# Perceiver block: row-centred Wo, W2, b2 and x+bo, layer-norm scale applied behind the projections, reordered last chunks and a shorter gating chain

## The chip, the core and the metric

The kernel runs on 1 core of one Trainium2 chip. The metric is device time in microseconds (us): the median of 3 runs before the change is 346.46 (346.03 to 347.64). The engines are TensorE (PE, matmuls; its weight loads are shown as PEld), VectorE (DVE), ScalarE (ACT), GpSimd (POOL) and SyncE (SP, which issues the transfers here). They run side by side and wait for each other through semaphores.

## The reference, cut to what matters

```python
x = x + xattn(layernorm(x), ctx, ctx)     # 128 queries, 12544 keys, 16 heads of 16, softmax; ... @ Wo.T + bo
x = x + attn(layernorm(x))                # kqv = x @ W1 + b1; causal mask, no softmax; ... @ W2 + b2
x = x + ffn(layernorm(x))                 # top-1 of 8 experts, capacity 16 tokens, 256 -> 1024 -> 256, relu

def layernorm(x): return (x - mean(x)) / sqrt(var(x) + 1e-5)
def attn(x):
    k, q, v = heads(split(x @ W1 + b1))
    return merge(where(tril, q @ k.T, 0.0) @ v) @ W2 + b2
def ffn(x):
    gates = softmax(x @ wg); idx = argmax(gates)
    loc = cumsum(one_hot(idx), 0) - 1     # place in the expert's queue; dropped from the 16th on
    return gate * (relu(x_e @ w1[e]) @ w2[e])
```

There are 128 tokens of 256 features, so a token is a partition and x is one 128x256 tile.

## The kernel before, in words

**The stream.** The 12544 context rows come in 49 chunks (`NCH`) of 256. `pe_pass` runs over them. A chunk needs keys (`pe_keys`, L407) and values (`pe_values`, L423), which PE works out two and one chunks ahead, then four scores (`pe_scores`, L444; 8 products of 128x128 each), an exponential of each on ACT (`act_weights`, L582, 128x1024 elements), and four weighted products (`pe_weighted`, L459), which accumulate into the banks `o_ps`. Scores i = 0, 1 belong to the first half of the chunk's keys and i = 2, 3 to the second. The weighted products of i = 2, 3 run one chunk later. Scores need a free bank `s_ps`, so they wait for the exponential of two scores earlier; the exponential waits for the weighted product that last read its weights tile. DVE splits the keys (`dve_keys`, L619) and copies the values (`dve_values`, L628) for each chunk, SP spreads the split keys with three transfers per chunk (`stack_high`, `stack_low`, L307). The first 9 and the last 8 chunks are written out, the others are a loop. Behind the first chunks SP also loads the weights of what follows: nine transfers on one semaphore, `rows` (`weight_loads`, L323 to L329).

**The attended rows.** After the last chunk DVE and ACT copy `o_ps` to SBUF, PE transposes it (`pe_attended`, L723), DVE sums it and sets two flags (L887 to L894) which say whether the exponentials stayed finite, then divides by the softmax's denominators (`dve_attended`, L711, L713); PE transposes that and multiplies by Wo (`pe_wo`, L730, L735). Every engine reads the flag (`if_overflowed`, L746) and jumps over a general version of the stream that only runs if the first one overflowed. PE reads a second flag, `fine`, and goes on with `rest`.

**The rest.** x1 = product + x + bo (L924). Layer norm: DVE takes the moments (L753, L755), POOL the reciprocal root (`pool_rstd`, L380, L382), DVE the normed rows (`dve_normed`, L759), PE transposes them (`pe_turn`, L771) and DVE copies the transpose out (`dve_turned`, L764). PE then forms queries and keys (L1049), scores (L1072), values (`pe_values_part`, L1056 for the bias row, L1057) and the mean over wg's rows (L1078); DVE masks the scores (L943), and PE multiplies by the values (L1086) and by W2 (L1091). x2 = product + x1 + b2 (L956). Its transpose times a centred wg gives the logits (L1100). A chain of short DVE steps (L965 to L985) finds the expert, the place in its queue (one product with a triangle, L1104) and the dispatch matrix; L1110 gathers the tokens, L1126 and L1145 are the experts' two layers, L1171 puts the rows back and L1011 adds x2. SP loads the second layers' weights (8 MB) once the attended rows are there (L801).

**The order around the change.** It is written out by hand, per engine, as the code stands; each engine runs its own list in order. `pe_idle(n)` (L780) issues n products of 128x512 bf16 whose result nobody reads; they stand where PE waits: 6 behind Wo, 10 at the head of `rest`, 8 behind W2, 3 and 4 in the gating.

## Time and profile before

| | |
|---|---|
| median of 3 runs | 346.46 us (346.03 to 347.64) |
| the profiled execution, its own time | 345.69 us |
| its span (first to last instruction) | 343.6 us |
| time around the span | 2.09 us |
| mean granted TensorE clock | 0.995 of full speed |
| busy: PE, ACT, DVE, POOL | 329.0, 249.2, 90.5, 63.2 us |
| a chunk of the stream in the steady state | 5.70 us (scores at 34.30 and at 40.00 us in the chain) |
| end of the stream's last product | 295.43 us |

A row of the profile names the line of the kernel, the engine, the operation, and output<-inputs. A time in brackets at a row's end is how long the engine sat idle before it, and what ended that. The chain is the work that ended last, followed back from the last instruction: what stands in it sets the end. An fp32 product shows as two records (x4 is two products).

### The profile page before, as it was taken

To read this page: it belongs to the slowest core of one execution; us is meant where nothing else is said; L and a number is where in the kernel's file an instruction comes from. 1 tells how busy PE (TensorE), PEld (TensorE's weight loads), DVE (VectorE), ACT (ScalarE), POOL (GpSimd) and SP (SyncE) were. 2 spreads that over 40 slices of the span, in tenths; PEclk is the share of its full clock that TensorE was granted. 3 is DMA by queue.
4 is the path that set the end of the run, shared out by engine and by line. 5 is a ranking of instruction groups with operands and counts; after the bars stand their busy time and mean duration, and the time that the engine had idled before them with its cause. 6 is when DMAs were issued, how large, how long until landed. Compare 5 with 4: busy or idle time off the path is not lost.

```text
span 343.6 us, 14563 instructions
## 1 busy us (share of the span) xinstructions
PE 329.0 (96%) x6287; PEld 262.1 (76%) x6287; DVE 90.5 (26%) x165; ACT 249.2 (73%) x313; POOL 63.2 (18%) x72
## 2 busy tenths in 40 slices
PE   8699999999999999999999999999999998798895
PEld 4478888888888888888888888888888886555352
DVE  5722121213121313121212121212222221344421
ACT  3498888888889897988888888888888888200120
POOL 6212121212121212121222212121212110010000
PEclk9999999999999999999999999999999999989999
DMA  7449534337463363553633735437333411199200
GB/s 260 137 126 275 158 97 138 112 116 245 121 236 116 114 237 120 168 184 108 243 108 122 229 123 178 175 105 247 104 124 110 125 49 50 22 418 423 122 2 17
DMA packets 32721, 52.93 MB, mean 154 GB/s; under 512 B 3888, under 2 KB 23600, under 8 KB 30640
## 3 DMA queue, kind: packets, MB, share of 16 engines
q1 hardware_dynamic: 32544, 52.33, 45.3%
q8 instruction: 24, 0.39, 0.5%
q10 hardware_dynamic: 144, 0.13, 0.1%
q14 instruction: 9, 0.07, 0.1%
HBM read 33.05 MB, written 0.13 MB: 97 GB/s over the span
## 4 chain that ended last, share of the span: by engine, by line
PE 93%; DVE 3%; ACT 2%; issue 1%; POOL 0%; DVEq 0%; ACTq 0%; POOLq 0%
PE o_ps L459 26%; PE k_ps L407 20%; PE v_ps L423 18%; PE s_ps L444 16%; PE s_ps L1126 2%; PE o_ps L780 2%; PE o_ps L502 2%; ACT weights_f L582 1%; PE k_ps L1145 1%; PE v_ps L1145 1%; PE k_ps L735 1%; PE s_ps L1072 1%; PE s_ps L1171 0%; PE v_ps L1057 0%; DVE chunk_max L636 0%
## 5 line engine op out<-in xcount | busy, mean ns | idle before, releaser
L582 ACT ACTIVATE weights_f<-s_ps 128x1024 f32<-128x1024 f32 x196 | 189.7, 1021 | 40.1 <-PE s_ps L444 40.0
L374 POOL TENSOR_TENSOR ctx_lo<-ctx_f,ctx_hi 128x512 f16<-128x512 f32 x49 | 56.7, 1158 | 216.3 <-ACT ctx_hi L558 216.3
L459 PE MATMUL o_ps<-weights_f,v_st 128*17 128x128 f32 x3136 | 95.1, 273 | 0.0
L619 DVE SCALAR_TENSOR_TENSOR k_lo<-k_ps,k_hi 128x512 f16<-128x512 f32 x49 | 33.9, 692 | 206.3 <-ACT k_hi L564 206.3
L459 PEld LDWEIGHTS o_ps<-weights_f,v_st 128*17 128x17 f32 x3136 | 81.4, 98 | 5.1
L444 PE MATMUL s_ps<-q_st,kst 64*128 64x128 f16 x1568 | 61.4, 217 | 2.3 <-ACT weights_f L582 1.8
L444 PEld LDWEIGHTS s_ps<-q_st,kst 64*128 64x128 f16 x1568 | 44.0, 94 | 23.4 <-issue 17.4
L407 PE MATMUL k_ps<-ctx_hi,wk_hi 128*128 128x256 f16 x196 | 37.9, 275 | 0.0
L423 PE MATMUL v_ps<-wv_hi,ctx_hi 128*128 128x256 f16 x196 | 37.4, 273 | 0.0
L407 PE MATMUL k_ps<-ctx_hi,wk_lo 128*128 128x256 f16 x196 | 37.4, 273 | 0.0
L423 PE MATMUL v_ps<-wv_lo,ctx_hi 128*128 128x256 f16 x196 | 37.4, 273 | 0.0
L423 PE MATMUL v_ps<-wv_hi,ctx_lo 128*128 128x256 f16 x196 | 37.4, 273 | 0.0
L407 PE MATMUL k_ps<-ctx_lo,wk_hi 128*128 128x256 f16 x196 | 37.4, 273 | 0.0
L628 DVE TENSOR_SCALAR v_st<-v_ps 128x512 f32<-128x512 f32 x49 | 33.3, 681 | 3.6 <-PE v_ps L423 3.6
L558 ACT ACTIVATE ctx_hi<-ctx_f 128x512 f16<-128x512 f32 x49 | 31.0, 632 | 2.2 <-DMA ctx_f<-in_ctx_t 2.2
L564 ACT ACTIVATE k_hi<-k_ps 128x512 f16<-128x512 f32 x49 | 29.3, 599 | 2.3 <-PE k_ps L407 2.3
L407 PEld LDWEIGHTS k_ps<-ctx_lo,wk_hi 128*128 128x128 f16 x196 | 19.2, 98 | 2.3
L423 PEld LDWEIGHTS v_ps<-wv_lo,ctx_hi 128*128 128x128 f16 x196 | 19.2, 98 | 2.2
L407 PEld LDWEIGHTS k_ps<-ctx_hi,wk_lo 128*128 128x128 f16 x196 | 19.2, 98 | 2.2
L423 PEld LDWEIGHTS v_ps<-wv_hi,ctx_lo 128*128 128x128 f16 x196 | 19.2, 98 | 2.2
L423 PEld LDWEIGHTS v_ps<-wv_hi,ctx_hi 128*128 128x128 f16 x196 | 19.0, 98 | 2.3
L407 PEld LDWEIGHTS k_ps<-ctx_hi,wk_hi 128*128 128x128 f16 x196 | 15.3, 97 | 6.4 <-issue 0.3
(143 smaller groups left out, 124.4 us busy)
## 6 DMA issues: line engine op xcount, KB each, us to landing
m_sb<-in_m SPq DMA_DIRECT2D x16, 1024.0 KB, 5.5
ctx_f<-in_ctx_t SPq DMA_DIRECT2D x49, 256.0 KB, 2.8
kst<-k_hi SPq DMA_DIRECT2D x98, 128.0 KB, 2.1
kst<-k_lo SPq DMA_DIRECT2D x48, 128.0 KB, 2.1
wq_sb<-in_wq SPq DMA_DIRECT2D x1, 768.0 KB, 5.5
w_sb<-in_w SPq DMA_DIRECT2D x1, 768.0 KB, 6.1
m_sb<-in_wk SPq DMA_DIRECT2D x1, 256.0 KB, 2.8
m_sb<-in_wv SPq DMA_DIRECT2D x1, 256.0 KB, 5.6
```

The source lines that it names most:

```text
L374: nc.gpsimd.tensor_tensor(ctx_lo[b][:, :, :], ctx_f[c.parity(k)][:, :, :], ctx_hi[b][:, :, :], ALU.subtract).then_inc(s("ctx_lo"), 1)
L407: mm = nc.tensor.matmul(k_ps3[:, m, :], w[:, e, m * P:(m + 1) * P], src[b][:, e, :], start=(n == 0), stop=(n == 5))
L423: mm = nc.tensor.matmul(v_ps3[:, t, :], src[b][:, e, t * P:(t + 1) * P], w[:, e, :], start=(n == 0), stop=(n == 5))
L444: mm = nc.tensor.matmul(s_ps[half][:, a * 512 + j * T:a * 512 + (j + 1) * T], kst[b][rows, p, key0:key0 + P], q_st[rows, p, :], start=True ...
L459: mm = nc.tensor.matmul(o_ps[half][PR * j:PR * j + VC, col:col + T], v_st[b][:, t, half * HH + h, :], weights_of(c, i)[:, w:w + T], start= ...
L502: nc.tensor.matmul(o_ps[half][:, :], zeros[:, 0:P], zeros[:, :], start=True, stop=False, skip_group_check=True)
L558: nc.scalar.activation(ctx_hi[b][:, :, :], ctx_f[c.parity(k)][:, :, :], ACT.Copy).then_inc(s("ctx_hi"), 1)
L564: nc.scalar.activation(k_hi[c.parity(k)][:, :, :], k_ps3, ACT.Copy, scale=1.0 / GROWN)\
L582: nc.scalar.activation(weights_of(c, i)[:, :], s_ps[i % 2][:, :], ACT.Exp).then_inc(s("weights"), 1)
L619: nc.vector.scalar_tensor_tensor(out=k_lo[b][:, :, :], in0=k_ps3, scalar=1.0 / GROWN, in1=k_hi[b][:, :, :], op0=ALU.mult, op1=ALU.subtract ...
L628: nc.vector.tensor_scalar(v_st[b][:, :, :, 0:HD], v_ps3.rearrange("p t (h d) -> p t h d", h=H), 1.0 / GROWN, None, ALU.mult)\
L780: nc.tensor.matmul(o_ps[1][:, :], idle[:, 0:P], idle[:, 0:512], start=True, stop=True)
```

## The change

1. Wo (`wo_sb`), W2 (`w2_sb`), b2 and x + bo (`x_bo`) get a 257th column. In chunks 3 to 8 of the stream DVE takes each row's mean off and writes it to that column (`dve_centring`), so that x1 and x2 come out of their sums as deviations from the mean with the mean beside them.
2. Layer norm then needs no subtraction ahead of the projections: PE transposes x1 and x2 as they are, ACT copies the transposes out (`act_turned`). DVE takes the variance beside that. The scale 1/std is applied behind the projections: to the mask (`causal_r`), to the values, and to the sum that gives x2. The biases of queries, keys and values are added by products with one row of std (`pe_biases`; a product of std with the identity and an ACT copy make that row). b1 is loaded as 4 rows of 128, on partitions 0, 32, 64 and 96.
3. In the last two chunks PE's scores and weighted products stand in another order.
4. The finite check is taken off the road to Wo: `dve_attended` comes ahead of the flags, the count of finite rows behind the transpose of the attended rows, the flags behind `xa_t`.
5. The idle products go from 6 + 10 around Wo to 3 ahead of, 1 within and 1 behind it and 1 behind the transpose; from 8 behind W2 to 1 + 1; from 3 + 4 in the gating to 3 + 3, with 1 behind L1110.
6. Gating: no cast of the expert's number, no separate slot number (its limit moves into the step before, its sum into the dispatch step), no mean over wg. Normed rows for the gather come from ACT. The transposes of the dispatch matrix move behind the first quarter of the experts' first layer, whose first half waits only for ACT's half of the gathered tokens. A 128x256 DVE step, `x2_full`, adds the mean to x2 again.

The next rows are PE's list from the second half of chunk 46 to the last product of chunk 48, before. `weights_f4`, `weights_f5` hold the exponentials of chunk 47's second half, `kst0` the keys and `v_st0` the values of chunk 48, `v_st3` the values of chunk 47.

```order
L459 MATMUL o_ps0<-weights_f0,v_st3 17x128 x8
L459 MATMUL o_ps1<-weights_f1,v_st3 17x128 x8
L444 MATMUL s_ps0<-q_st,kst0 128x128 x8
L444 MATMUL s_ps1<-q_st,kst0 128x128 x8
L444 MATMUL s_ps0<-q_st,kst0 128x128 x8
L444 MATMUL s_ps1<-q_st,kst0 128x128 x8
L459 MATMUL o_ps0<-weights_f4,v_st3 17x128 x8
L459 MATMUL o_ps1<-weights_f5,v_st3 17x128 x8
L459 MATMUL o_ps0<-weights_f0,v_st0 17x128 x8
L459 MATMUL o_ps1<-weights_f1,v_st0 17x128 x8
L459 MATMUL o_ps0<-weights_f2,v_st0 17x128 x8
L459 MATMUL o_ps1<-weights_f3,v_st0 17x128 x8
```

The same stretch of PE's list with the change:

```order
L447 MATMUL s_ps0<-q_st,kst0 128x128 x8
L462 MATMUL o_ps0<-weights_f0,v_st3 17x128 x8
L447 MATMUL s_ps1<-q_st,kst0 128x128 x8
L462 MATMUL o_ps1<-weights_f1,v_st3 17x128 x8
L462 MATMUL o_ps0<-weights_f4,v_st3 17x128 x8
L462 MATMUL o_ps1<-weights_f5,v_st3 17x128 x8
L447 MATMUL s_ps0<-q_st,kst0 128x128 x8
L447 MATMUL s_ps1<-q_st,kst0 128x128 x8
L462 MATMUL o_ps0<-weights_f0,v_st0 17x128 x8
L462 MATMUL o_ps1<-weights_f1,v_st0 17x128 x8
L462 MATMUL o_ps0<-weights_f2,v_st0 17x128 x8
L462 MATMUL o_ps1<-weights_f3,v_st0 17x128 x8
```

The first two scores of chunk 48 have moved up to stand ahead of chunk 47's first two products, and its last two scores stand behind all four products of chunk 47, where they stood ahead of two of them.

The next rows are PE's list behind the transposes of the attended rows up to the first queries, before. `flag` is the read of `fine`; rows 780 are idle products.

```order
L1022 MATMUL k_ps<-ones,n_ok 1x1 x2
L730 MATMUL s_ps0<-c_sb,xa 128x128 x2
L735 MATMUL k_ps<-wo_sb,xa_t 128x256 x2
L780 MATMUL o_ps1<-c_sb 128x512 x6
L1177 TENSOR_LOAD flag
L1177 ISA x2
L1177 COMPARE_AND_BRANCH
L780 MATMUL o_ps1<-c_sb 128x512 x10
L771 MATMUL s_ps0<-c_sb,xn 128x128 x2
L1049 MATMUL s_ps1<-xn_t,w1_sb 128x128 x4
```

The same stretch with the change:

```order
L824 MATMUL o_ps1<-c_sb 128x512 x3
L757 MATMUL s_ps0<-c_sb,xa 128x128 x2
L762 MATMUL v_ps<-ones,n_ok 1x1 x2
L824 MATMUL o_ps1<-c_sb 128x512
L768 MATMUL k_ps<-wo_sb,xa_t 128x257 x2
L824 MATMUL o_ps1<-c_sb 128x512
L1220 TENSOR_LOAD flag
L1220 ISA x2
L1220 COMPARE_AND_BRANCH
L815 MATMUL s_ps0<-c_sb,x1 128x128 x2
L824 MATMUL o_ps1<-c_sb 128x512
L1085 MATMUL s_ps1<-xn_t,w1_sb 128x128 x4
```

The count of finite rows (1x1) now stands behind the transposes of the attended rows, 5 idle products surround Wo and 1 stands behind x1's transposes where 16 stood in a row, and the transposes take x1, not the normed rows.

The last rows are SP's list at chunk 1, where the second group of `rows` transfers is issued, before and with the change:

```order
L302 DMA ctx_f<-in_ctx_t 128x512 [waits fast_ctx_lo]
L327 DMA b1c_sb<-in_b1c 128x4
L329 DMA bo_sb<-in_bo 128x256
L329 DMA b1v_sb<-in_b1v 128x256
L329 DMA b_sb<-in_b 128x256
L307 DMA kst<-k_hi 32x4x512 [waits fast_k_hi]
```

```order
L305 DMA ctx_f<-in_ctx_t 128x512 [waits fast_ctx_lo]
L330 DMA b_rows<-in_b1c 4x128x1
L332 DMA bo_sb<-in_bo 128x256
L332 DMA b1v_sb<-in_b1v 128x256
L332 DMA b_sb<-in_b 128x256
L310 DMA kst<-k_hi 32x4x512 [waits fast_k_hi]
```

b1 goes out as 4 rows of 128 single elements where it went as 128 rows of 4; the other transfers keep their places.

The diff, cut to its core:

```diff
             if c == 1:
-                sp.dma_start(b1c_sb[:, :], b1c).then_inc(pro("rows"), 16)
+                sp.dma_start(b1_rows[::EW, :], b1c.rearrange("p c -> c p"), allow_slow_non_contiguous=True).then_inc(pro("rows"), 16)
...
-                for i in (0, 1):
-                    pe_scores(pe, s, c, i)
+                final = c.it is None and c.u == NCH - 1
+                if not final:
+                    for i in (0, 1):
+                        pe_scores(pe, s, c, i)
...
-                for i in (2, 3):
-                    pe_scores(pe, s, c, i)
+                if not final:
+                    for i in (2, 3):
+                        pe_scores(pe, s, c, i)
                 if c.has(-1):
                     for i in (2, 3):
                         pe_weighted(pe, s, Chunk(c.u - 1, c.it), i)
+                if final:
+                    for i in (2, 3):
+                        pe_scores(pe, s, c, i)
                 for i in (0, 1):
+                    if c.it is None and c.u == NCH - 2:
+                        pe_scores(pe, s, Chunk(NCH - 1), i)
                     pe_weighted(pe, s, c, i)
             chunks(pe, body)
...
+                if first and c.it is None and 3 <= c.u < HEAD:
+                    dve_centring(dve, c.u - 3)
...
+            if n == 0:
+                dve.wait_ge(pro("rows"), 16 * ROW_DMAS)
+                nc.vector.tensor_tensor(x_bo[:, 0:D], x_sb[:, :], bo_sb[:, :], ALU.add).then_inc(pro("row_steps"), 1)
+                dve.wait_ge(pro("row_steps"), 1)
+            w = (x_bo[:, :], b2_sb[:, :], wo_sb[:, 0, :], wo_sb[:, 1, :], w2_sb[:, 0, :], w2_sb[:, 1, :])[n]
+            nc.vector.bn_stats(stats[:, :], w[:, 0:D]).then_inc(pro("row_steps"), 1)
+            dve.wait_ge(pro("row_steps"), 2 * n + 2)
+            nc.vector.bn_aggr(moments[:, :], stats[:, :]).then_inc(pro("row_steps"), 1)
+            dve.wait_ge(pro("row_steps"), 2 * n + 3)
+            nc.vector.tensor_scalar(w[:, 0:D], w[:, 0:D], moments[:, 0:1], None, ALU.subtract).then_inc(pro("centred"), 1)
+            nc.vector.tensor_copy(w[:, D:D + 1], moments[:, 0:1]).then_inc(pro("centred"), 1)
...
-            pe.wait_ge(pro("rows"), 16 * ROW_DMAS)
+            if n == 1:
+                pe.wait_ge(epi("n_ok"), 1)
+                for half in range(2):
+                    mm = nc.tensor.matmul(v_ps[0:1, 0:1], n_ok[:, half:half + 1], ones[:, :], start=(half == 0), stop=(half == 1))
+                mm.then_inc(epi("all_ok"), 1)
+                pe_idle(1)
+            pe.wait_ge(pro("centred"), CENTRED)
             pe.wait_ge(epi("xa_t"), n)
             for e in range(KT):
-                mm = nc.tensor.matmul(k_ps[:, 0:D], xa_t[:, e, :], wo_sb[:, e, :], start=(e == 0), stop=(e == KT - 1))
+                mm = nc.tensor.matmul(k_ps[:, 0:D + 1], xa_t[:, e, :], wo_sb[:, e, :], start=(e == 0), stop=(e == KT - 1))
...
+        def act_turned(act, s):
+            act.wait_ge(s("xn_t_ps"), 1)
+            nc.scalar.activation(xn_t[:, :, :], s_ps[0][:, 0:D].rearrange("p (e q) -> p e q", e=KT), ACT.Copy)\
+              .then_inc(s("xn_t"), 1)
...
-            pool_rstd(pool, ln1)
             nc.gpsimd.memset(v_bd[:, :, :], 0.0).then_inc(epi("v_bd_zero"), 1)
-            nc.gpsimd.memset(mean_of[:, :], 1.0 / D).then_inc(epi("mean_of"), 1)
-            pool_rstd(pool, ln2)
+            pool.wait_ge(ln1("var"), 1)
+            nc.gpsimd.tensor_tensor(std[:, :], var[:, :], plus_half[:, :], ALU.pow).then_inc(epi("std"), 1)
+            nc.gpsimd.tensor_tensor(rstd[:, :], var[:, :], minus_half[:, :], ALU.pow).then_inc(ln1("rstd"), 1)
+            pool.wait_ge(ln2("var"), 1)
+            nc.gpsimd.tensor_tensor(rstd[:, :], var[:, :], minus_half[:, :], ALU.pow).then_inc(ln2("rstd"), 1)
...
+            act_turned(act, ln1)
+            act.wait_ge(epi("std_ps"), 1)
+            nc.scalar.activation(std_rows[:, :], v_ps[:, D:D + T], ACT.Copy).then_inc(epi("std_rows"), 1)
...
             nc.vector.tensor_reduce(o_sum[:, :], o_sb[:, :].rearrange("p (i q) -> p i q", i=2), AX_X, ALU.add)\
-              .then_inc(epi("o_sum"), 1)
-            dve.wait_ge(epi("o_sum"), 1)
+              .then_inc(epi("dve_rows"), 1)
+            dve_attended(dve, 1)
+            dve.wait_ge(epi("dve_rows"), 1)
...
             dve_xa_t(dve, 1)
+            dve.wait_ge(epi("all_ok"), 1)
+            nc.vector.tensor_scalar(flag[0:1, 0:1], v_ps[0:1, 0:1], 2 * P - 0.5, None, ALU.is_lt)\
+              .then_inc(epi("flag"), 1)
+            nc.vector.tensor_scalar(flag[0:1, 1:2], v_ps[0:1, 0:1], 2 * P - 0.5, None, ALU.is_gt)\
+              .then_inc(epi("fine"), 1)
...
-            dve.wait_ge(epi("xbo"), 1)
             dve.wait_ge(epi("wo_ps"), 1)
-            nc.vector.tensor_tensor(x1[:, :], k_ps[:, 0:D], x_sb[:, :], ALU.add).then_inc(epi("x1"), 1)
+            nc.vector.tensor_tensor(x1[:, :], k_ps[:, 0:D + 1], x_bo[:, :], ALU.add).then_inc(epi("x1"), 1)
...
+            dve_variance(dve, ln1, x1)
+            nc.vector.tensor_tensor(x1b[:, :], x1[:, :], b2_sb[:, :], ALU.add).then_inc(epi("dve_rows"), 1)
+            dve.wait_ge(ln1("rstd"), 1)
+            nc.vector.tensor_scalar(causal_r[:, :], causal, rstd[:, 0:1], None, ALU.mult).then_inc(epi("dve_rows"), 1)
...
+                nc.vector.tensor_tensor(q_bd[m][:, :, :], q_tp2[m][:, 0:T].unsqueeze(1).to_broadcast([P, 2, T]),
+                                        at["pair"].unsqueeze(2).to_broadcast([P, 2, T]), ALU.mult)\
+                  .then_inc(epi("q_bd"), 1)
...
-                        causal.unsqueeze(1).unsqueeze(1).to_broadcast([P, 2, 2, T]), ALU.mult)\
+                        causal_r[:, :].unsqueeze(1).unsqueeze(1).to_broadcast([P, 2, 2, T]), ALU.mult)\
...
-            nc.vector.tensor_tensor(x2[:, :], k_ps[:, 0:D], x1b[:, :], ALU.add).then_inc(epi("x2"), 1)
+            nc.vector.scalar_tensor_tensor(out=x2[:, :], in0=k_ps[:, 0:D + 1], scalar=rstd[:, 0:1], in1=x1b[:, :],
+                                           op0=ALU.mult, op1=ALU.add).then_inc(epi("x2"), 1)
...
-            nc.vector.tensor_copy(expert[:, :], top_at[:, 0:1]).then_inc(epi("slot_steps"), 1)
-            dve.wait_ge(epi("slot_steps"), 1)
-            nc.vector.tensor_scalar(mask[:, :], at["slot"][:, 0:E], expert[:, 0:1], None, ALU.is_equal)\
+            nc.vector.tensor_tensor(mask[:, :], at["slot"][:, 0:E], top_at[:, 0:1].to_broadcast([P, E]), ALU.is_equal)\
...
-            nc.vector.tensor_tensor(picked[:, :], k_ps[:, 0:E], mask[:, :], ALU.mult).then_inc(epi("slot_steps"), 1)
+            nc.vector.scalar_tensor_tensor(out=picked[:, :], in0=k_ps[:, 0:E], scalar=C + 1.0, in1=mask[:, :],
+                                           op0=ALU.min, op1=ALU.mult).then_inc(epi("slot_steps"), 1)
...
-            nc.vector.scalar_tensor_tensor(out=slot_of[:, :], in0=place[:, :], scalar=C + 1.0, in1=first_slot[:, :],
-                                           op0=ALU.min, op1=ALU.add).then_inc(epi("slot_steps"), 1)
...
-            nc.vector.tensor_scalar(disp[:, :], at["slot"], slot_of[:, 0:1], None, ALU.is_equal)\
+            nc.vector.tensor_scalar(disp[:, :], at["slot"], place[:, 0:1], first_slot[:, 0:1], ALU.subtract, ALU.is_equal)\
...
+            nc.vector.tensor_scalar(x2_full[:, :], x2[:, 0:D], x2[:, D:D + 1], None, ALU.add).then_inc(epi("dve_rows"), 1)
...
             def rest():
-                pe_idle(10)
-                pe_turn(pe, ln1, xn, ln1("xn"))
...
+                pe_turn(pe, ln1, x1, epi("x1"))
+                pe_idle(1)
...
+                def pe_biases(m):
+                    for part, done in ((1, "q_t_ps"), (0, "k_t_ps")):
+                        row = EW * (part * KT + m)
+                        nc.tensor.matmul((k_tp, q_tp2)[part][m][:, 0:T], b1_rows[row:row + 1, :],
+                                         std_rows[row:row + 1, :], start=False, stop=True).then_inc(epi(done), 1)
+                pe.wait_ge(ln1("xn_t"), 1)
+                pe_queries_keys(0)
+                pe.wait_ge(epi("std"), 1)
+                nc.tensor.matmul(v_ps[:, D:D + T], std[:, 0:1].to_broadcast([P, P]), ident, start=True, stop=True)\
+                  .then_inc(epi("std_ps"), 1)
+                for e in range(KT):
+                    nc.tensor.matmul(k_ps[:, 0:D], xn_t[:, e, :], w1_sb[:, e, 2 * D:3 * D], start=(e == 0), stop=False)
+                pe.wait_ge(epi("std_rows"), 1)
+                pe_biases(0)
+                nc.tensor.matmul(k_ps[:, 0:D], std_rows[0:1, :], b1v_sb[0:1, :], start=False, stop=True)\
+                  .then_inc(epi("v_ps"), 1)
+                pe_queries_keys(1)
+                pe_biases(1)
...
-                pe.wait_ge(epi("mean_of"), 1)
-                for e in range(KT):
-                    mm = nc.tensor.matmul(k_ps[:, D:D + E], mean_of[:, :], wg_sb[:, e, :], start=(e == 0), stop=(e == KT - 1))
-                mm.then_inc(epi("wg_mean"), 1)
...
-                pe.wait_ge(epi("xd_t_a"), 1)
-                pe.wait_ge(epi("xd_t_b"), 1)
...
                     for e in range(KT):
+                        if g == 0 and n == 0:
+                            pe.wait_ge(epi(("xd_t_a", "xd_t_b")[e]), 1)
...
                 pe_up(0, 0)
+                for g in range(NG):
+                    mm = nc.tensor.transpose(o_ps[0][:, g * T:(g + 1) * T], disp[:, g * P:(g + 1) * P], ident)
+                mm.then_inc(epi("disp_t_ps"), 1)
...
             pe_wo(pe, 1)
-            pe_idle(6)
+            pe_idle(1)
```

## Rows read from the trace of the kernel before

**Rows 1.** The page: the whole execution.

```profile
span 343.6 us, 14563 instructions
```

**Rows 2.** Timeline, end of the stream, PE and ACT: start us, us, engine, line, operation [idle before].

```profile
287.94 1.94 PE L459 MATMUL o_ps<-weights_f,v_st 128*17 128x128 f32 x64
...
290.25 3.77 ACT L582 ACTIVATE weights_f<-s_ps 128x1024 f32<-128x1024 f32 x4 [0.73 <-PE s_ps L444]
...
292.57 2.81 PE L459 MATMUL o_ps<-weights_f,v_st 128*17 128x128 f32 x96
```

**Rows 3.** Timeline, from the attended rows to the first queries.

```profile
295.94 0.69 DVE L887 TENSOR_REDUCE o_sum<-o_sb 128x2 f32<-128x512 f32 x1
...
297.16 0.15 DVE L892 TENSOR_SCALAR flag<-k_ps 1x1 int32<-1x1 f32 x1 [0.33 <-PE k_ps L1022]
...
297.57 0.42 DVE L713 TENSOR_TENSOR xa<-s_ps,rden 128x256 f32<-128x256 f32 x1
...
298.05 0.44 PE L730 MATMUL s_ps<-c_sb,xa 128*128 128x128 f32 x2 [0.93 <-DVE xa L713]
...
298.67 4.24 SPq L801 DMA_DIRECT2D m_sb<-in_m  x8
...
299.09 2.04 PE L735 MATMUL k_ps<-wo_sb,xa_t 128*128 128x256 f32 x4 [0.61 <-DVE xa_t L740]
...
300.92 4.41 PE L780 MATMUL o_ps<-c_sb 128*128 128x512 bf16 x16
...
301.24 0.42 DVE L924 TENSOR_TENSOR x<-k_ps,x_sb 128x256 f32<-128x256 f32 x1 [2.29 <-PE k_ps L735]
...
302.74 0.58 POOL L382 TENSOR_TENSOR rstd<-rstd,minus_half 128x1 f32<-128x1 f32 x1
...
306.07 1.16 PE L1049 MATMUL s_ps<-xn_t,w_sb 128*128 128x128 f32 x8 [0.52 <-DVE xn_t L764]
```

**Rows 4.** The chain in order of time, W2 to the experts: start us, us, what.

```profile
313.80 1.13 PE k_ps L1091 x4
...
314.93 1.73 PE o_ps L780 x8
...
319.89 0.17 DVE slot_of L982
...
320.50 1.15 PE s_ps L1110 x4
...
322.24 5.36 PE s_ps L1126 x48
```

**Rows 5.** Windows: stretch, its us, busy us of PE, PEld, DVE, ACT, POOL, granted clock, DMA.

```profile
295.50:299.00 3.50, 1.33 (x10) 0.76 (x10) 2.79 (x9) 0.34 (x1) 0.00 (x0) 1.00 0.00 0
...
299.10:302.50 3.40, 3.40 (x8) 1.89 (x9) 1.03 (x3) 0.00 (x0) 0.07 (x1) 0.50 0.88 277
```

**Rows 6.** Timeline, the causal attention.

```profile
308.67 0.66 PE L1056 MATMUL v_ps<-b1v_sb,ones_row 1*128 1x256 f32 x2
...
310.64 0.69 DVE L943 TENSOR_TENSOR attn<-s_ps,c_sb 128x512 f32<-128x512 f32 x1 [0.56 <-PE s_ps L1072]
...
311.78 0.61 PE L1078 MATMUL k_ps<-wg_sb,mean_of 128*128 128x8 f32 x4
```

**Rows 7.** Timeline, chunks 2 to 4 of the stream: SP, PE, DVE.

```profile
33.80 0.60 SPq L307 DMA_DIRECT2D kst<-k_lo  x1
...
39.93 0.62 PE L444 MATMUL s_ps<-q_st,kst 64*128 64x128 f16 x16
...
43.35 0.69 DVE L619 SCALAR_TENSOR_TENSOR k_lo<-k_ps,k_hi 128x512 f16<-128x512 f32 x1 [4.41 <-ACT k_hi L564]
```

**Rows 8.** DMA issues: KB each, us to landing.

```profile
kst<-k_lo SPq DMA_DIRECT2D x48, 128.0 KB, 2.1
...
b1c_sb<-in_b1c SPq DMA_DIRECT2D x1, 2.0 KB, 3.6
```

**Rows 9.** The page: a DMA queue with its packets, MB, share of 16 engines.

```profile
q10 hardware_dynamic: 144, 0.13, 0.1%
```

More of the change, by code:

```diff
@@ L131, in perceiver_kernel @@
         minus_half = sb("minus_half", [P, 1])
-        ones_row = sb("ones_row", [1, T])
+        plus_half = sb("plus_half", [P, 1])
+        var = sb("var", [P, 1])
+        std = sb("std", [P, 1])
+        std_rows = sb("std_rows", [P, T])
+        causal_r = sb("causal_r", [P, P])
         o_sb = sb("o_sb", [P, 512])
@@ L189, in perceiver_kernel @@
         neg_top = sb("neg_top", [P, 1])
-        expert = sb("expert", [P, 1])
         exps = sb("exps", [P, E])
@@ L228, in perceiver_kernel @@
         ROW_DMAS = 9
+        CENTRED = 12
         CLEARED = 4 + RING
@@ L858, in _ @@
             nc.scalar.activation(out_t[:, 1, :], o_ps[1][:, 0:T], ACT.Copy).then_inc(epi("out_t"), 1)
+            act_turned(act, ln2)
+            act.wait_ge(ln2("rstd"), 1)
+            nc.scalar.activation(xn[:, :], x2[:, 0:D], ACT.Copy, scale=rstd[:, 0:1]).then_inc(ln2("xn"), 1)
             act.wait_ge(epi("neg_top"), 1)
-            act.wait_ge(epi("top_at"), 1)
             nc.scalar.activation(exps[:, :], v_ps[:, 0:E], ACT.Exp, bias=neg_top[:, 0:1], scale=rstd[:, 0:1],
@@ L1010, in _ @@
             dve.wait_ge(epi("combined"), 1)
-            nc.vector.scalar_tensor_tensor(out=res[:, :], in0=s_ps[1][:, 0:D], scalar=gate[:, 0:1], in1=x2[:, :],
+            dve.wait_ge(epi("dve_rows"), 4)
+            nc.vector.scalar_tensor_tensor(out=res[:, :], in0=s_ps[1][:, 0:D], scalar=gate[:, 0:1], in1=x2_full[:, :],
                                            op0=ALU.mult, op1=ALU.add).then_inc(epi("res"), 1)
@@ L1019, in _ @@
             pe_attended(pe, 1)
-            pe.wait_ge(epi("n_ok"), 1)
-            for half in range(2):
-                mm = nc.tensor.matmul(k_ps[0:1, 0:1], n_ok[:, half:half + 1], ones[:, :], start=(half == 0), stop=(half == 1))
-            mm.then_inc(epi("all_ok"), 1)
+            pe_idle(3)
             def general():
@@ L1039, in rest, with pe_queries_keys @@
             def rest():
-                pe_idle(10)
-                pe_turn(pe, ln1, xn, ln1("xn"))
-                pe.wait_ge(ln1("xn_t"), 1)
-                for m in range(KT):
-                    for part, done in ((1, "q_t_ps"), (0, "k_t_ps")):
+                pe_turn(pe, ln1, x1, epi("x1"))
+                pe_idle(1)
+                def pe_queries_keys(m):
+                    for part in (1, 0):
                         for e in range(KT):
                             col = part * D + m * P
-                            mm = nc.tensor.matmul((k_tp, q_tp2)[part][m][:, 0:T],
-                                                  w1_sb[:, e, col:col + P], xn_t[:, e, :],
-                                                  start=(e == 0), stop=(e == KT - 1))
-                        mm.then_inc(epi(done), 1)
```

104 lines of the change are left out of this document (39 added, 65 removed).

## Prediction, made before the changed kernel was run

> **What bounds the kernel now.** I read the page first [rows 1], then the chain of work that ended last, then the timeline of the end, engine by engine. Nothing of the change speeds up the stream that makes up the first 295 us; the change works on the last 50 us, where the chain shows which wait ends last. There are four kinds of lost time there.
>
> - In the last chunk ACT sits idle for 0.73 us before its four exponentials, because PE first does four products; PE then runs six products in a row behind them [rows 2].
> - The finite check stands on the road to Wo: DVE's sum ends at 296.63 (295.94 + 0.69), the flag at 297.31, and only then DVE goes on to `xa` [rows 3].
> - Wo's two products take 2.04 us [rows 3], W2's two of the same size 1.13 [rows 4]. The granted clock says why: full (2.4 GHz) from 295.5 to 299.0, where PE was busy for only 1.33 of 3.50 us, and half (1.2 GHz) from 299.1 to 302.5, where it was busy throughout [rows 5].
> - Behind Wo the 16 idle products hold PE from 300.92 to 305.33 [rows 3], and the 8 behind W2 hold it for 1.73 us [rows 4].
>
> **The change part by part**, in seven stretches that follow one another on the chain. Plus is longer.
>
> (a) End of the stream. The exponentials of chunk 47 end at 289.52 (290.25 less 0.73 of idling). A product costs 0.47 us (1.94 for four; 2.81 for six), an exponential 0.94 (3.77 for four) [rows 2]. Now chunk 48's first score comes behind two products, so ACT starts as soon as its weights tile has been read, at about 289.7; the third exponential waits for a score that stands behind four more products, until about 291.7; two exponentials and one product later, at about 294.3, the stream is done, where it was 295.4 (292.57 + 2.81). **-1.1.** At least the idle 0.73 goes; ACT's own four exponentials allow 1.5 at most (289.52 + 4 x 0.94 + one product).
>
> (b) End of the stream to Wo. The check moves behind `xa`: 297.31 - 296.63 = **-0.7**, at least 0.4 if the new idle products (three ahead of `xa`'s transposes, one ahead of Wo) get in the way. Three cost some 0.7 us and stand in the gap between the sum and `xa`.
>
> (c) Wo. With PE filled in that gap I take the full clock: 2.04 to 1.13, **-0.9**; nothing if the clock still falls.
>
> (d) Wo to the first queries, 301.13 (299.09 + 2.04) to 306.07 [rows 3], 4.94 us. The layer norm (moments, POOL's two steps, normed rows) leaves the path; so do the idle products. What is left: x1's sum 0.42, its transposes 0.44, a copy out of PSUM of about 0.42 on ACT, and 0.15 of hand-overs [rows 3], 1.43 us. One thing takes cover away: DVE reads the flag and jumps just ahead of x1, and the flag now comes late, about 297.35 on the clock of before (Wo starts at 299.09 - 1.1 - 0.7 = 297.3). SP shows what that costs: flag at 297.31, first transfer behind the jump at 298.67, 1.36 us [rows 3]. So DVE is there at 298.7 and Wo's product at about 298.5: 0.2 late. 1.43 + 0.2 - 4.94 = **-3.3**. Bounds: no delay at the one end; at the other all of the 2.29 us that DVE sat idle ahead of x1 before [rows 3], 0.9 more than I take. The page "DMA: Bandwidth & Descriptors" of the Trainium skill (section "Latency and other measured facts") gives about 0.6 us as the least for such a load; by it the jump would be over before Wo is and (d) would be -3.5. I keep SP's row, which holds load and jump together.
>
> What now stands beside this path: variance, POOL's std (0.58 a power [rows 3]) and 1/std. std is wanted only behind four products of queries and keys (1.16 us [rows 3]), the mask's scale later still. ACT's and POOL's jumps have the same 1.36 us and are wanted a microsecond later. The second layers' weights start when SP has jumped, 298.7 as before.
>
> (e) First queries to W2, 306.07 to 313.80 [rows 3, 4]. Gone: the mean over wg, 0.54 on the path (0.61 as it stands in the timeline) [rows 6]. New on PE: std times identity (one 128x128 product) and four bias products of 128 columns. A bias product of 256 columns takes 0.66 alone [rows 6], eight records of 128 take 1.16 [rows 3]; I take 0.25 each, five of them, 1.25. Values move ahead of the scores; they used to cover DVE's masking (0.69 a piece [rows 6]), which now leaves PE waiting for some 0.4. -0.54 + 1.25 + 0.4 = **+1.1**; 0.6 if a one-row product costs less, 1.8 if more.
>
> (f) W2 to the gather, 313.80 to 320.50 [rows 4]. The transposes of x2 start when x2 is there (about 0.48 and 0.15 of hand-overs), not after 1.73 us of idle products: -1.1. Two DVE steps go (the cast and the slot number), each 0.17 with some 0.02 of hand-over [rows 4]: -0.4. Normed rows come from ACT beside the gating, at no cost as long as they are there before the dispatch matrix, some 2 us later. **-1.5**, 1.2 to 1.6.
>
> (g) Gather to the experts. From the gather's end (320.50 + 1.15 = 321.65) to 322.24 is 0.6 us [rows 4]; starting on ACT's half leaves 0.25, and two transposes (0.25 without their tail) move onto the path. **-0.1**, from -0.35 to +0.1. `x2_full` stands beside 21 us of expert products.
>
> The first chunks: DVE gets six times about 1.3 us of work, one per chunk, and sits idle for 4.41 us in each [rows 7]. No cost while the `rows` transfers are there.
>
> Sum: -1.1 - 0.7 - 0.9 - 3.3 + 1.1 - 1.5 - 0.1 = -6.5 us. Against the profiled execution (345.69 us, a span of 343.6 [rows 1] and 2.09 around it) that is 339.2; it ran 0.8 under the median of the runs, so against the median 346.46 - 6.5 = **340.0 us**.
>
> **The rivals.**
>
> *The clock falls all the same.* For it: before, it fell behind 3.50 us in which PE worked for 1.33 [rows 5], and the change takes 31 idle products down to 15. Against: PE is now filled to about three quarters from the stream's end to the first queries, since x1 is turned at once. Price: 3.4 us at half clock with PE busy are 1.7 us of lost work [rows 5], on Wo and the projections: 341.7; with a second fall in the gating 343.4.
>
> *The flag's read becomes the wait.* The 16 idle products also covered PE's own read of `fine`, and nothing in the trace shows its length. If DVE's or PE's is as long as DVE's 2.29 us of idling, x1 or its transposes come 0.9 late: 340.9; twice SP's 1.36 would give 341.4. In this form the change removes the idle products without getting what it removed them for.
>
> *The transfer of b1 stalls the stream.* It is now 512 pieces of 4 bytes to 4 rows. If the rows decide how many of the 16 engines share it, 128 pieces stand on each of four, ahead of chunk 4's keys. Those were issued at 33.80, land 2.1 us later, 35.9 [rows 7, 8], and PE wants them at 39.93 [rows 7]: 4.0 us of slack. What a piece costs: 144 packets took 0.1% of 16 engines' span [rows 9], 38 ns each, 57 at most with the rounding, and those carried 0.9 KB. At 57 ns 128 of them are 7.3 us, a stall of 3.3 and 343.3 us; at 38 ns 0.9 and 340.9. From 82 ns a piece the stall eats the whole 6.5; if one engine carried all 512, at 38 ns each 19.5 us, the stall would be 15.5 and the time 355.5, **slower** than before. Against it: 128 pieces of 16 bytes landed within 3.6 us, among large transfers [rows 8], so a small piece is cheap. The same page of the skill (section "Why a DMA increments its semaphore by 16 and not by 1") has the number of engines divide the slowest dimension on both sides, and its "Rules for kernel authors" have a strided last dimension go out element by element; by those two it is four engines with 128 pieces each, the case at 340.9 to 343.3. No run here shows yet which.
>
> **How the numbers follow.** My forecast, 339.0 to 341.2, has 0.62; the clock 0.20; the flag 0.09; b1 0.03 with a stall that leaves a gain and 0.03 with a loss; 0.03 for a larger gain than the bounds allow. The low ends of all terms give -1.5 - 0.7 - 0.9 - 3.5 + 0.6 - 1.6 - 0.35 = -7.95, 338.5. Upwards 342.7 takes in one fall of the clock with a delay of the flag, and most of b1's stalls. Range **338.5 to 342.7**. Half a per cent (1.7 us) is about what a measurement of this kernel can tell from no change: faster than 344.7 in 0.95, within in 0.02 (two falls and a stall together), slower in 0.03 (b1 on one engine).
>
> **What would show it.** In the changed profile: last product at about 1.1 us earlier relative to the stream's steady part; `xa` straight behind the sum; a granted clock of 1.00 throughout the end and Wo at 1.1 us; x1 to first queries about 1.4 us; first queries to W2 near 8.8; W2 to gather near 5.2; the stream's period untouched in chunks 3 to 9. It is wrong if a stretch of 0.50 stands after the stream, if DVE idles ahead of x1 beyond Wo's end by over half a microsecond, or if PE waits for `kst` near 40 us.

## The result, and the profile after the change

The changed kernel takes 343.84 us (median of 20 runs), the kernel before 346.35 us (20 runs): a ratio of 0.9934, 95% interval 0.9913 to 0.9956. It is faster, by 2.5 us where 6.5 were forecast, and lies outside the range of 338.5 to 342.7. The ratio leaves out three slow runs of the changed kernel (347.71, 348.55 and 349.54 us, at a clock of 0.980 and less). The profiled execution took 343.64 us.

The page gives the span; the rows behind it are the timeline of the changed kernel at the places of [rows 2] and [rows 3].

```profile
span 341.8 us, 14561 instructions
```

```profile
18.65 1.94 ACT L593 ACTIVATE weights_f<-s_ps 128x1024 f32<-128x1024 f32 x2 [0.19 <-PE s_ps L447]
...
290.98 3.94 ACT L593 ACTIVATE weights_f<-s_ps 128x1024 f32<-128x1024 f32 x4 [0.50 <-PE o_ps L462]
...
294.98 0.63 PE L462 MATMUL o_ps<-weights_f,v_st 128*17 128x128 f32 x16 [0.17 <-ACT weights_f L593]
...
296.16 0.69 DVE L939 TENSOR_REDUCE o_sum<-o_sb 128x2 f32<-128x512 f32 x1
...
298.44 0.13 DVE L967 TENSOR_SCALAR flag<-v_ps 1x1 int32<-1x1 f32 x1
...
298.67 1.11 PE L768 MATMUL k_ps<-wo_sb,xa_t 128*128 128x257 f32 x4
...
299.90 0.52 POOL L870 MEMSET v_bd<- 128x512 f32 x1 [21.05 <-issue]
...
299.95 4.67 SPq L845 DMA_DIRECT2D m_sb<-in_m  x8
...
300.14 0.43 DVE L973 TENSOR_TENSOR x<-k_ps,x_bo 128x257 f32<-128x257 f32 x1 [1.50 <-PE k_ps L768]
...
300.63 0.44 PE L815 MATMUL s_ps<-c_sb,x 128*128 128x128 f32 x2 [0.64 <-DVE x L973]
...
302.36 0.38 ACT L802 ACTIVATE xn_t<-s_ps 128x256 f32<-128x256 f32 x1 [6.30 <-issue]
...
302.79 2.08 PE L1085 MATMUL s_ps<-xn_t,w_sb 128*128 128x128 f32 x8 [1.51 <-ACT xn_t L802]
```

`xa` and Wo come as forecast (Wo 1.11 us long, at full clock). DVE sets the flag at 298.57 (298.44 + 0.13). POOL is back from its jump 1.33 us later, SP 1.38, DVE 1.57. ACT, which now has x1's transpose to copy, starts at 302.36: 3.79 us behind the flag and 1.29 us behind the transposes (300.63 + 0.44). The read of the flag is not what holds it: in the trace's rows of the tile `flag` (durations in ns, then first and last start in us) ACT's read takes 0.50 us and is over before 299.2.

```profile
L779 ACTq TENSOR_LOAD <-flag x1: 497/497/497, 298.6 to 298.6; - x1
```

The eight records of the first queries and keys then take PE 2.08 us, where [rows 3] have 1.16. The windows of the same stretch say why (stretch, its us, busy us of PE, PEld, DVE, ACT, POOL, granted clock, DMA):

```profile
299.00:302.30 3.30, 1.64 (x8) 0.71 (x6) 1.52 (x5) 0.00 (x0) 1.31 (x3) 1.00 0.39 89
...
302.30:305.80 3.50, 3.01 (x12) 2.92 (x13) 0.29 (x1) 0.66 (x2) 0.40 (x1) 0.54 1.01 421
...
305.80:309.00 3.20, 3.20 (x29) 2.28 (x28) 0.47 (x2) 0.28 (x2) 0.00 (x0) 0.97 1.00 420
```

PE was busy for 1.64 of 3.30 us while it waited for ACT, at full clock; behind that, with 3.01 of 3.50 us busy, it is granted 0.54 of full speed, nearly the half level (1.2 of 2.4 GHz). The chain of the changed kernel, in order of time, has the same wait as "issue", which is time in which the engine waited for nothing that the profile shows:

```profile
301.08 1.28 issue
...
302.36 0.39 ACT xn_t L802
...
302.79 2.08 PE s_ps L1085 x8
...
313.39 1.15 PE k_ps L1133 x4
...
318.75 1.13 PE s_ps L1152 x4
...
320.10 1.85 PE s_ps L1166 x16
```

By stretches, from these rows and those of before ([rows 2] to [rows 4]; spans from the pages):

| stretch | forecast | before | after | difference |
|---|---|---|---|---|
| start to the first exponential | 0 | 17.69 | 18.65 | +0.96 |
| (a) first exponential to DVE's sum | -1.1 | 278.25 | 277.51 | -0.74 |
| (b) sum to Wo | -0.7 | 3.15 | 2.51 | -0.64 |
| (c) Wo | -0.9 | 2.04 | 1.11 | -0.93 |
| (d) Wo to the first queries | -3.3 | 4.94 | 3.01 | **-1.93** |
| (e) first queries to W2 | +1.1 | 7.73 | 10.60 | **+2.87** |
| (f) W2 to the gather | -1.5 | 6.70 | 5.36 | -1.34 |
| (g) gather to the experts | -0.1 | 1.74 | 1.35 | -0.39 |
| experts to the end of the span | 0 | 21.36 | 21.70 | +0.34 |
| sum | -6.5 | 343.6 | 341.8 | -1.8 |

Three rows carry the miss: (d), (e) and the start. Of the 20 runs of the changed kernel five have a granted clock of 0.995 and more over the whole span and took 341.99 to 342.75 us, ten have 0.992 to 0.994 and took 343.32 to 344.61, so the lower clock is in most runs but not in all, though a mean over the span doesn't say where it fell. The other five, at 0.980 and less, took 346.71 to 349.54; none of them was profiled, and what they lost stays open.

### The profile page after: what moved, and what is told of

Same layout as the page of the kernel before. It is cut to its first block, busy times and chain, and to the rows that moved or that the text cites. A ratio compares the mean times of both kernels' runs of the same rounds, so it can differ in the third digit from the quotient of the medians.

```text
span 341.8 us, 14561 instructions
## 1 busy us (share of the span) xinstructions
PE 326.8 (96%) x6275; PEld 260.6 (76%) x6277; DVE 94.2 (28%) x186; ACT 250.6 (73%) x317; POOL 63.3 (19%) x70
## 2 busy tenths in 40 slices
DMA packets 33349, 52.93 MB, mean 155 GB/s; under 512 B 4260, under 2 KB 24484, under 8 KB 31268
## 4 chain that ended last, share of the span: by engine, by line
PE 92%; DVE 3%; issue 2%; ACT 2%; POOL 0%; DVEq 0%; ACTq 0%; POOLq 0%
PE o_ps L462 26%; PE k_ps L410 20%; PE v_ps L426 18%; PE s_ps L447 16%; PE s_ps L1166 2%; PE o_ps L505 2%; ACT weights_f L593 1%; PE k_ps L1185 1%; PE v_ps L1185 1%; PE s_ps L1085 1%; DVE attn L992 1%; PE s_ps L1118 0%; PE k_ps L1101 0%; PE s_ps L1214 0%; DVE chunk_max L647 0%
## 5 line engine op out<-in xcount | busy, mean ns | idle before, releaser
L462 PE MATMUL o_ps<-weights_f,v_st 128*17 128x128 f32 x3136 | 95.7, 273 | 0.2 <-ACT weights_f L593 0.2
L462 PEld LDWEIGHTS o_ps<-weights_f,v_st 128*17 128x17 f32 x3136 | 81.1, 97 | 5.8 <-ACT weights_f L593 0.5
```

The lines of the kernel that those rows point to most:

```text
L462: mm = nc.tensor.matmul(o_ps[half][PR * j:PR * j + VC, col:col + T], v_st[b][:, t, half * HH + h, :], weights_of(c, i)[:, w:w + T], start= ...
```

## The experiments

Medians are of 6 runs, in experiment 5 of 9; the kernel before stood at 346.25 to 346.4 us beside them.

**1. VectorE copies x1's transpose.**

```diff
-            act_turned(act, ln1)
...
-            dve_variance(dve, ln1, x1)
+            nc.vector.bn_stats(stats[:, :], x1[:, 0:D]).then_inc(ln1("stats"), 1)
+            dve_turned(dve, ln1, 1.0)
+            dve.wait_ge(ln1("stats"), 1)
...
```

> Edit: VectorE, not ScalarE, copies the transpose of x1 out of PSUM (between its two moment steps); all else as in the change. Theory A: ScalarE comes back from its jump over the general version only 2.9 us after its branch, 1.28 us after the transposes are there, and PE's clock falls in that gap; without it the copy ends at about 301.7 instead of 302.75, the first queries start 1.0 us earlier, the clock stays full: 2.7 us less than the change, about 341.1 us. Rival B: the clock falls in any case for want of idle products; then only the 1.0 goes: about 342.8 us, with a stretch at 0.50 in the projections. Rival C: ScalarE was not late but waited for something that VectorE waits for too: no change, 343.8.

Measured: 341.62 us, 0.9859 [0.9831, 0.9888] of before. In its timeline Wo starts at 298.99; the queries follow 2.91 us behind that, where it was 4.12 in the change (302.79 - 298.67), and run at full speed:

```profile
301.42 0.42 DVE L797 TENSOR_SCALAR xn_t<-s_ps 128x256 f32<-128x256 f32 x1
...
301.90 1.16 PE L1089 MATMUL s_ps<-xn_t,w_sb 128*128 128x128 f32 x8 [0.30 <-DVE xn_t L797]
```

Theory A's price, 2.7, came as 2.2; B and C gave no more than 1.0 and nothing. The profiled execution, the slowest of six, has a stall elsewhere, which is taken up in experiment 5.

**2. The second layers' weights later.**

```diff
-            sp.wait_ge(epi("attended"), 1)
+            sp.wait_ge(ln1("xn_t"), 1)
             for e in range(E):
                 sp.dma_start(m2_sb[:, e, :, :], m2[e]).then_inc(epi(f"m2_{e // EG}"), 16)
```

> Edit: SyncE issues the eight transfers of the experts' second layers only when x1's transpose is copied out (some 2.8 us later); all else as in the change. If ScalarE's return from its jump is late because the transfer of its code stands among these 8 MB, it returns within 1.6 us of its branch, as the other engines do within 0.6, the copy starts when the transposes are there (301.1) and 1.3 to 3.0 us go: 341 to 342.5. If the fetch takes its time by itself, ScalarE still starts 2.9 us after its branch and the time stays at 343.8 within 0.5.

Measured: 342.64 us, 0.9901 [0.9869, 0.9932]. The flag, ACT's copy and the first queries in its timeline, and then the DMA queues from 298.4 to 302.9 us that carry code (packets, MB, share of 16 engines):

```profile
297.61 0.13 DVE L967 TENSOR_SCALAR flag<-v_ps 1x1 int32<-1x1 f32 x1
...
301.80 0.38 ACT L802 ACTIVATE xn_t<-s_ps 128x256 f32<-128x256 f32 x1 [6.57 <-issue]
...
302.24 1.16 PE L1085 MATMUL s_ps<-xn_t,w_sb 128*128 128x128 f32 x8 [1.79 <-ACT xn_t L802]
```

```profile
q14 instruction: 5, 0.04, 3.2%
...
q8 instruction: 1, 0.02, 1.8%
```

ACT starts 4.06 us behind the flag although nothing but transfers of code runs in that window: contention with the 8 MB is out. These transfers are also over well before ACT starts; from 300.1 to 301.8 us the trace has none at all:

```profile
DMA packets 0, 0.00 MB, mean 0 GB/s; under 512 B 0, under 2 KB 0, under 8 KB 0
```

The median is 1.2 us under the change's, against the expectation, but the two intervals overlap, and the profiled execution (341.51 us) is the fastest of the six. It has no fall of the clock: PE waited 1.79 us for ACT here (1.51 in the change) and was then granted full speed. So a gap of this length is followed by a fall in some executions and not in others.

**3. Six idle products while ACT is late.**

```diff
                 pe_turn(pe, ln1, x1, epi("x1"))
-                pe_idle(1)
+                pe_idle(6)
```

> Edit: six idle products instead of one behind the transposes of x1, so that PE is busy until about 302.2 while ScalarE is late; nothing else. Theory: ScalarE's start stays at about 302.4, but the granted clock stays 1.00 through queries, keys and values: the 1.7 us that 3.41 us at half clock cost go, about 342.1. If the clock falls all the same: 343.8 as the change.

Measured: 342.6 us, 0.9902 [0.9871, 0.9932]. Timeline, and the window that answers to 302.30 to 305.80 of the change:

```profile
302.24 0.38 ACT L802 ACTIVATE xn_t<-s_ps 128x256 f32<-128x256 f32 x1 [6.91 <-issue]
...
302.68 1.16 PE L1085 MATMUL s_ps<-xn_t,w_sb 128*128 128x128 f32 x8 [1.05 <-ACT xn_t L802]
```

```profile
302.30:305.80 3.50, 3.12 (x21) 2.41 (x21) 0.42 (x1) 0.88 (x3) 0.00 (x0) 1.00 1.02 410
```

ACT is later still, 4.40 us behind the flag (297.71 + 0.13); the clock stays at 1.00 and the products take 1.16 us. From the queries to W2 this execution takes 9.08 us, where the change's profile has 10.60: those 1.5 us are the clock's share. That the idle products kept the clock up is not shown: experiment 2 kept it without them and has much the same median, and two of the six runs here have 0.994.

**4. ScalarE runs on behind its branch.** ACT reads `fine` and has its rest inside the branch, as PE has; the general version stands behind it, where before ACT jumped over it.

```diff
-            if_overflowed(act, general)
+            def rest():
                 act_turned(act, ln1)
...
+            act.wait_ge(epi("fine"), 1)
+            with act.If(act.value_load(flag[0:1, 1:2], min_val=0, max_val=1)):
+                rest()
+            def again():
+                general()
+                rest()
+            if_overflowed(act, again)
```

> Edit: ScalarE reads the flag that says fine and runs the rest straight behind its branch, as PE does, with the general version placed behind it; nothing else. If the jump to code that lies far ahead is what takes ScalarE 2.9 us, its branch now goes on at the next instruction, ScalarE waits for the transposes alone (start at 301.1) and 1.3 us plus the clock's 1.7 go: about 341.0. If it is the read of the flag or the branch as such, ScalarE still starts near 302.4 and the time stays near 343.8.

Measured: 340.96 us, 0.985 [0.982, 0.988]. ACT's copy, the first queries and W2 in its timeline:

```profile
300.30 0.38 ACT L802 ACTIVATE xn_t<-s_ps 128x256 f32<-128x256 f32 x1 [5.04 <-PE s_ps L815]
...
300.74 1.16 PE L1094 MATMUL s_ps<-xn_t,w_sb 128*128 128x128 f32 x8 [0.26 <-ACT xn_t L802]
...
309.81 1.14 PE L1142 MATMUL k_ps<-w_sb,out_t 128*128 128x257 f32 x4 [0.38 <-ACT out_t L908]
```

The copy starts 0.03 us behind the transposes (300.27). From Wo's end (298.98) to the queries it takes 1.76 us, -3.18 against before, and from the queries to W2 9.07, +1.34. The read of the flag (0.48 us) and a branch that is not taken fall into ACT's wait for the transposes and delay nothing; the jump was the cost.

**5. b1 as four whole rows.**

```diff
-                sp.dma_start(b1_rows[::EW, :], b1c.rearrange("p c -> c p"), allow_slow_non_contiguous=True).then_inc(pro("rows"), 16)
+                sp.dma_start(b1_rows[::EW, :], b1c).then_inc(pro("rows"), 16)
...
-        "b1c": np.ascontiguousarray(b1[:2 * D].reshape(4, P).T),
+        "b1c": np.ascontiguousarray(b1[:2 * D].reshape(4, P)),
```

> Edit: the host lays b1 out as 4 rows of 128, so that the same 2 KB go as 4 whole rows instead of 512 single elements; all else as in the change. Theory: the elements hold SyncE's queue (the transfer issued right behind them took 1.7 to 4.4 us to issue in four profiles, 0.81 before), and where that exceeds the slack the keys of chunk 4 are late, as in the profile with VectorE's copy, whose chunk 3 lasts 6.80 instead of 5.70 us. Then the next issue takes under 0.9 us, chunk 3 lasts 5.70, and the median falls by 0.3 to 1.1: 342.7 to 343.5. If the elements cost nothing on average: 343.8 within 0.3.

What led to it stands in the timeline of experiment 1, SP and PE around chunk 4: the issue right behind b1, the last issue of chunk 4's keys, and the scores that waited for them. The row behind it is the same keys in the chain, from issue to landing.

```profile
30.25 4.40 SPq L332 DMA_DIRECT2D bo_sb<-in_bo  x1
...
36.89 0.62 SPq L310 DMA_DIRECT2D kst<-k_lo  x1
...
41.21 0.62 PE L447 MATMUL s_ps<-q_st,kst 64*128 64x128 f16 x16 [1.03 <-DMA kst<-k_lo]
```

```profile
36.89 4.27 DMA kst<-k_lo
```

The issue comes 3.09 us later than before (33.80, [rows 7]), and the landing takes 4.27 us where 2.1 is the median ([rows 8]). PE wanted the keys at 40.18; with only one of the two delays they would have been there by 39.0.

The same issue of `bo` in the change, and in this experiment:

```profile
31.57 1.99 SPq L332 DMA_DIRECT2D bo_sb<-in_bo  x1
```

```profile
31.23 0.40 SPq L332 DMA_DIRECT2D bo_sb<-in_bo  x1
```

Measured: 343.09 us, 0.9921 [0.9887, 0.9956]. The issue takes 0.40 us, and chunk 3 lasts 5.70. With single elements it took 1.69 to 4.40 us in five profiles, and once, at 4.40, the keys came too late and the stream stood for 1.03 us. Not every long issue behind b1 is the elements': with whole rows the second one, `b1v`, took 1.50 and 1.66 us in experiments 8 and 9, where 0.42 to 0.44 is usual. The median's 0.75 us are within the expectation and also within the spread of the runs.

**6. Both repairs**, 4 and 5 together.

> Edit: b1 as 4 whole rows and ScalarE running on behind its branch, together; all else as in the change. If the two costs are separate, they add: 340.96 less 0.3 to 1.1, 339.9 to 340.7, with the executions above 341.3 gone. If the late keys and the late ScalarE only show in turn, 341.0.

Measured: 341.09 us (340.65 to 341.42), 0.9856 [0.9822, 0.989]. That is no less than experiment 4: the sum that was expected did not come. The spread is narrower (1.74 us there, 0.77 here), but that b1 costs the median anything isn't shown.

**7. The old order in the last two chunks**, on top of 6; the edit takes back the hunks of `pe_pass` shown in the change.

> Edit: the kernel with both repairs, with the order of scores and weighted products in the last two chunks put back to that of the kernel before; all else as there. The new order took 0.74 us off the stream in the profiles (from the first exponential to the sum 277.51 against 278.25 us); my forecast had 1.1. So this kernel is 0.74 us slower than the one with both repairs, with 278.25 us in that stretch; 1.1 if the forecast's term was right and something else took 0.4.

Measured: 341.46 us, 0.37 more than experiment 6, 0.9876 [0.9842, 0.9911]. The first exponential and DVE's sum in its timeline:

```profile
17.78 1.94 ACT L585 ACTIVATE weights_f<-s_ps 128x1024 f32<-128x1024 f32 x2 [0.19 <-PE s_ps L447]
...
296.03 0.69 DVE L940 TENSOR_REDUCE o_sum<-o_sb 128x2 f32<-128x512 f32 x1
```

278.25 us between them, as in the kernel before; 277.52 in experiment 6. The order is worth 0.73 us; the medians alone would not have told it.

**8. VectorE runs on as well**, on top of 6: the edit of experiment 4 on DVE's side.

```diff
-            if_overflowed(dve, general)
+            def rest():
                 dve.wait_ge(epi("wo_ps"), 1)
                 nc.vector.tensor_tensor(x1[:, :], k_ps[:, 0:D + 1], x_bo[:, :], ALU.add).then_inc(epi("x1"), 1)
...
+            dve.wait_ge(epi("fine"), 1)
+            with dve.If(dve.value_load(flag[0:1, 1:2], min_val=0, max_val=1)):
+                rest()
```

> Edit: as the kernel with both repairs, and VectorE too runs on behind its branch instead of jumping. x1 starts 0.36 us after Wo's product in the change, 0.06 of it a hand-over; without the jump it starts 0.06 after it: 0.3 us less than the kernel with both repairs. If the 0.36 is the read of the flag and not the jump: the same as that kernel.

Measured: 340.39 us, 0.9836 [0.9801, 0.9872]; that is 0.7 under experiment 6, within the spread of the runs. Wo and x1 in its timeline, then two windows of the attention:

```profile
298.53 1.11 PE L768 MATMUL k_ps<-wo_sb,xa_t 128*128 128x257 f32 x4
...
299.67 0.43 DVE L982 TENSOR_TENSOR x<-k_ps,x_bo 128x257 f32<-128x257 f32 x1 [1.17 <-PE k_ps L768]
```

```profile
305.00:308.60 3.60, 2.65 (x39) 1.62 (x39) 2.52 (x5) 0.64 (x2) 0.00 (x0) 1.00 1.02 430
...
308.60:312.00 3.40, 3.02 (x31) 2.01 (x20) 0.70 (x2) 0.28 (x1) 0.00 (x0) 0.50 1.02 429
```

x1 starts 0.03 us behind Wo's product (298.53 + 1.11), not 0.36: the jump was the 0.3. From Wo's end to the queries (301.07) it is 1.43 us. In the attention this execution has a fall of its own: 2.65 of 3.60 us busy, then half the clock.

**9. Idle products in the wait for the masked scores**, on top of 8.

```diff
                         if m == 1 and j % 2 == 0:
+                            if j == 0:
+                                pe_idle(4)
                             pe.wait_ge(epi("attn"), j // 2 + 1)
```

> Edit: as the kernel with both repairs and VectorE running on, and four idle products in the 0.94 us in which PE waits for the first masked scores. In three of seven profiles so far that have the change's attention (VectorE's copy, b1 whole, VectorE running on) the clock falls some 1.5 us behind this wait, and the stretches from the queries to the logits then last 0.8 to 1.3 us longer than in the others. Theory: with PE filled the fall does not come: queries to logits 11.8 us, the executions with a clock under 0.996 gone, median about 340.0 against 340.4. If the gap is not what the clock falls for: 340.4 and falls as before.

Measured: 340.24 us, all six between 340.08 and 340.37, 0.9824 [0.9791, 0.9856]. The same windows:

```profile
305.00:308.60 3.60, 3.18 (x41) 1.55 (x36) 2.99 (x6) 0.64 (x2) 0.00 (x0) 1.00 1.02 428
...
308.60:312.00 3.40, 2.42 (x19) 1.41 (x20) 1.21 (x5) 0.32 (x2) 0.00 (x0) 1.00 1.00 422
```

The clock stays up here, no run is under 0.996 over the whole span, and the six times hardly differ. Queries to logits take 11.90 us. This is the lowest median of all versions, 3.6 us under the change, if only 0.15 under experiment 8. That the idle products keep the clock up isn't shown: of the 24 runs of experiments 4, 6, 7 and 8, which lack them, 18 are at 0.996 and more too, so six out of six may be chance.

**10 and 11. The kernel before, two more profiles** (one run each, 345.74 and 346.57 us).

> The kernel before, once more, for its start. In the profiles so far the first exponential starts at 17.7 to 17.9 us (six) or at 18.4 to 18.7 us (the change and three of its variants). If the later start belongs to the change, this kernel starts at 17.7; if it belongs to the execution, it may start at 18.4 as well.

> The kernel before, a third look, for the same question: 17.7 if the later start belongs to the change, 17.7 or 18.4 if it belongs to the execution.

The first starts its exponentials at 17.87, the second at 18.35:

```profile
18.35 1.94 ACT L582 ACTIVATE weights_f<-s_ps 128x1024 f32<-128x1024 f32 x2 [0.19 <-PE s_ps L444]
```

The later start also occurs without the change. In the change it was x's tile that came late; in experiment 11, the kernel before, PE's 16 idle products at the very start last 6.36 us where they last 5.71 in the first profile. Eight of the 13 profiles start at 17.69 to 17.92, five at 18.35 to 18.65 (one of three before, four of ten with the change). So nothing shows it as a cost of the change, though it stood in its profile.

## Why the prediction was wrong, step by step

**(a)** was too large: 0.74 for 1.1. ACT does not start 0.2 us behind chunk 47's exponentials but 0.50, when the product that still reads its weights tile has ended (the row names L462); its four exponentials then run in one piece (3.94), so the third never waits for its score, and the last product takes 0.63 where I put 0.47. The sum itself was off too: 291.7 and two exponentials (0.94 each) and a product (0.47) are 294.05, not 294.3, so its terms forecast -1.3.

**(b), (c), (f)** came as worked out (-0.64, -0.93, -1.34). (c) gains only against executions in which Wo met the fall before: in experiment 11 Wo took 1.40 us, not 2.04, and six of the 36 runs of the kernel before that stood beside the experiments kept a clock of 1.000 and took 343.92 to 344.85 us. **(g)** with the stretch behind it gave -0.05 for -0.1: the transposes of the dispatch matrix fell into the experts' stretch.

**(d)** is the step that failed, and in one sentence of it: "ACT's and POOL's jumps have the same 1.36 us and are wanted a microsecond later". POOL's has (1.33). ACT's took 3.79, and what it delayed is the copy that the path goes through. The 0.2 us for DVE's jump was right in kind (0.36 behind Wo). With ACT running on, the stretch takes 1.76 us, -3.18 for the -3.3 that I had; with DVE too it takes 1.43, the sum without any delay. [rows 3] could not show ACT's jump: its first work behind it came ten microseconds later, and I priced it by SP's row where I should have bounded it from above. In the listing of the changed kernel, waits left out, ACT jumps over 171 rows, SP over 102, DVE over 79, POOL over 34, and SP, DVE and POOL were back within 1.6 us of the flag. The Trainium skill ("Runtime: NRT & Kernel Launch", section "Instruction fetch mechanics") says that a taken branch to code outside the pages at hand has to fetch it first, and stalls. The runs agree in part: transfers of code ran while ACT stood (experiment 2; the rows don't tell for which engine), and without the jump the stall is gone (experiment 4). With the change, the queue q14 carries four of them in the first 3 us behind the flag where ACT and DVE jump, three where only DVE does (experiments 4, 6, 7) and two where neither does (8, 9). But the first begins no sooner than 1.7 us behind the flag, when SP, DVE and POOL are back, and the last ends some 1 to 2 us before ACT's first work. What fills the rest of ACT's wait was not measured; that the fetch is all of it, and that the distance decides, is only argued.

**(e)** was close without the clock: +1.34 at full speed for +1.1, in part by luck, as PE waits 0.94 us for the masked scores (experiment 4) where I put 0.4. With the clock, +2.87: the 1.5 us between are the rival with the falling clock, which I had priced at 1.7 and given 0.20. My argument against it, that PE is filled to three quarters because x1 is turned at once, hung on (d): with ACT late PE was busy for 1.64 of 3.30 us. I also kept a rival of late starts, the flag's read, apart from the clock. The read was not it (0.50 us on ACT), and that nothing in the trace shows its length was a misreading, as the trace of the kernel before has it, below the 0.6 us that I cite as the least:

```profile
L746 ACTq TENSOR_LOAD <-flag x1: 490/490/490, 297.3 to 297.3; - x1
```

What came late was the jump of an engine that neither rival named, and it went with the clock: where ACT is late and the gap not filled (the change, experiments 2 and 5) 13 of 35 runs have 0.995 and more, where ACT is in time (1, 4, 6, 7, 8) 26 of 30. So a late ACT went with more runs at the lower clock, but not with a fall each time.

**b1's pieces** stalled the stream in one of five profiles, by 1.03 us, near the low end of that rival (0.9). What they hold up is not only transfers but SP's next issue, which that rival left out. That they go out one by one shows in the packets under 512 bytes: 4260 in the change, 3749 with whole rows, 511 less. The rule of the Trainium skill that the prediction drew on ("DMA: Bandwidth & Descriptors", section "Rules for kernel authors"), one piece per element, agrees with that. By how many engines they are shared stays open.

**The start** was put at 0, and no run speaks against it: a start as late also occurs without the change.

Together: the 6.5 us forecast lose 1.28 to ACT's jump, 1.5 to the clock and 0.4 in (a), which leaves about 3.3; the start of the profiled execution takes 0.96 more, and the other terms make up the rest to 1.8. The change's median gains more than its profile (2.5 us). With what experiments 4, 5, 8 and 9 add, the forecast's size is back: 346.27 less 340.24 is 6.0 us, but that is another kernel than the one forecast.
